# A fused attention and expert kernel: the second normalisation of blocks 2 and 3 moves from VectorE to ScalarE

## The chip, the cores and the metric

The kernel runs on one core of a Trainium2 chip. The metric is device time in microseconds (us) from launch to end, the median of several runs. The profile shows one execution, engine by engine: TensorE (PE, and PEld for its weight loads), VectorE (DVE), ScalarE (ACT), GpSimd (POOL) and SyncE (SP, which issues most DMAs).

## The reference

Eight images of 16 x 16 positions with 64 channels go through a convolutional attention (1x1 projections to 8 channels, softmax, projection back, residual), a layer normalisation and a self attention with residual, and a second normalisation with a layer of 16 experts of which each token takes the best two. Cut to what matters:

```
def _ln_t(v, eps=1e-05):
    m = jnp.mean(v, axis=-1, keepdims=True)
    s = jnp.var(v, axis=-1, keepdims=True)
    return (v - m) / jnp.sqrt(s + eps)

x = _L0_conv_ref(x, Wf, bf, Wg, bg, Wh, bh, Wo, bo, gamma)
t = _to_tokens(x)                        # 8 x 256 tokens of 64 channels
t = t + _L1_attn_ref(_ln_t(t))           # softmax(y y^T / 8) y
t = t + _L1_ffn_ref(_ln_t(t), gate_w, gate_b, w1, w2, w3)

# _L1_ffn_ref(z): gate = softmax(z gate_w + gate_b), the top two renormalised;
# for each of 16 experts: (silu(z w1) * (z w2)) w3, weighted by its gate and summed
```

The change concerns the inner `_ln_t(t)` of the last line, called z here.

## The kernel before

**Blocks and tiles.** The eight images are worked on in four blocks b = 0 to 3 of two images each. A block has 512 tokens, in T = 4 tiles of 128 tokens (one token per partition, 64 channels wide). Stage one runs all four blocks through the attentions. The expert phase then goes through 4 x 16 experts, block after block, and the last steps of stage one for later blocks are strewn in between.

**The second normalisation.** For a block, `bn2` and `var2` give mean and variance of the four tiles of `t2` into `mv` (mean in `mv[:, b, :, 0]`), `eps2` adds the epsilon on VectorE and lets POOL take the power -0.5 into `rstd` (128 x 4, semaphore `rstd2_ok`). `zc` subtracts the mean from `t2` into `tmp` for all four tiles in one instruction (128x256, L711), `z` multiplies by `rstd` into `ln` (128x256, L717) and raises `z_ok`. Then `zT` transposes `ln` on TensorE (L966; it waits for `z_ok`, and for `dT_ok` of the block before, since both use bank 7). ScalarE copies the upper part `zs` out of PSUM (L529), `z_lo` on VectorE makes the lower part, and `lg` gives the gate's products, from which `top`, `index`, `gap` and `route` make the weights `disp` of the experts. `rows` transposes them, ScalarE copies them to `dT` (L537), and SP writes them to DRAM and reads them back, spread over partitions, as `dd`.

**An expert.** TensorE fills an `h1` bank and an `h2` bank, two matmuls each (high and low half of the weights; L850). ScalarE makes `sil` = silu(h1) (L549, 128x512), VectorE makes `hid` = `sil` * h2 (L787; `hid` lies in the memory of `probs`, which is the name in the profile). There are two h1 banks, two h2 banks and two buffers `sil`, so that TensorE waits with h1 of an expert for `sil_ok` of the second before it, and with h2 for `hid_ok` of the second before it. After two experts, some time later, TensorE multiplies a pair of `hid` by `w3`, VectorE weighs the result by `dd` (`acc` or `xo`, L821) and POOL adds it up (L461).

**What sets the order.** Each engine runs its own list of instructions in order. The lists are all made by one walk through a plan written by hand, `PLAN`: a word such as `z2` is step z of block 2, and E is the next expert. A step that has a part on an engine stands in that engine's list where the plan has it. The lines that matter here:

```
... E lg1 E E lg_add1 E top1 E E E E index1 z2 gap1 E route1 E E E
rows1 E zT2 bn23 var23 z_lo2 E E lg2 lg_add2 E top2 E index2 gap2 E E eps23 E zc3 route2 E E z3
rows2 E E zT3 E z_lo3 E lg3 E lg_add3 E top3 E E E index3 E E gap3 E E route3 E ...
```

Engines meet only at semaphores. An engine that waits for one holds all that stands behind in its list.

Of the kernel before, what the change touches and what calls it, by code (L numbers as in the profile page):

```python
# [10 lines left out]
ALU = mybir.AluOpType  # L11
ACT = mybir.ActivationFunctionType
AX_X = mybir.AxisListType.X

P = 128
# [4 lines left out]
def conv_attn_moe_kernel(nc, x, Wf, bf, Wg, bg, Wh, bh, Wo, bo, gamma, gate_w, gate_b, w1, w2, w3, out):  # L20
# [15 lines left out]
    T = IPB * JT  # L36
    N = T * P
    BLOCKS = IMAGES // IPB
# [21 lines left out]
    with ExitStack() as ctx:  # L60
        def sb(name, shape, dt=F32):
            return ctx.enter_context(nc.sbuf_tensor(name, shape, dt))
# [4 lines left out]
        def sem(name):  # L67
            return ctx.enter_context(nc.semaphore(name))
# [41 lines left out]
        t2 = sb("t2", [P, BLOCKS, T, C])  # L110
        stats = sb("stats", [P, BLOCKS, T, 6])
        mv = sb("mv", [P, BLOCKS, T, 2])
        var_eps = sb("var_eps", [P, BLOCKS, T])
        rstd = sb("rstd", [P, BLOCKS, T])
        ln = sb("ln", [P, BLOCKS, JT, PAIR])
        yT = sb("yT", [P, BLOCKS, TOK])
        zs = sb("zs", [P, BLOCKS, N], F32R)
# [92 lines left out]
        ctx_ok = sem("ctx_ok")  # L210
        var2_ok = sem("var2_ok")
        z_ok = sem("z_ok")
        zs_ok = sem("zs_ok")
        lg_ok = sem("lg_ok")
        gap_ok = sem("gap_ok")
# [4 lines left out]
        rstd2_ok = sem("rstd2_ok")  # L220
# [37 lines left out]
        def tile_ln(b, t):  # L258

            return ln[:, b, t % JT, 1 + C * (t // JT):1 + C * (t // JT) + C]  # L260
# [209 lines left out]
        @block.scalar  # L470
        def _(act):

            for k, w in enumerate((Wf, Wg)):
                act.dma_start(w_stage[:, k * D:k * D + w.shape[1]], w).then_inc(wsmall_in, 16)
            def split(dst, src, done):

                nc.scalar.activation(dst[0:HALF], src[0:HALF], ACT.Copy).then_inc(done, 1)

            def attend(b, step):
                b0, b1 = bank[2 * b], bank[2 * b + 1]  # L480
                if step == "xT":
                    act.wait_ge(xT_ready, b + 1)
                    split(xs[:, b], b0, x_hi_ok)
                if step == "w_hi":

                    act.wait_ge(small_ok, 1)
                    nc.scalar.activation(small_hi, small[:], ACT.Copy).then_inc(small_hi_ok, 1)
                if step == "b_hi":

                    act.wait_ge(brow_in, 16 * 3)  # L490
                    act.wait_ge(bias_zeroed, 1)
                    nc.scalar.activation(bias_st[0:1], bias_row[:], ACT.Copy).then_inc(bias_hi_ok, 1)
                if step == "f":
                    act.wait_ge(f_ready, b + 1)
                    nc.scalar.activation(qs[0:HALF, b], b0[0:HALF], ACT.Identity,
                                         bias=f_bias[:, 0:1]).then_inc(f_hi_ok, 1)
                if step == "g":
                    act.wait_ge(g_ready, b + 1)
                    nc.scalar.activation(hi[:, b], b1[:], ACT.Copy).then_inc(g_hi_ok, 1)
                if step == "w12_hi":  # L500

                    es = slice(4 * b, 4 * b + 4)
                    act.wait_ge(w12_in[b], 16 * 4)
                    nc.scalar.activation(w12_hi[:, es, :], w12[:, es, :], ACT.Copy).then_inc(w12_hi_ok, 1)  # L504
                if step == "maxT":
                    act.wait_ge(rows_ready, b + 1)
                    split(xs[:, b], b0, nr_hi_ok)
                if step == "sT":

                    for i, src in enumerate((b1, b0)):  # L510
                        act.wait_ge(sT_ready[i], b + 1)
                        nc.scalar.activation(probs[:, b, i].rearrange("p m n -> p (m n)"), src[:],
                                             ACT.Exp).then_inc(e0_ok[i], 1)
                if step == "oT":
                    act.wait_ge(oT_ready, b + 1)
                    nc.scalar.activation(oT[:, b], b1[:, 0:TOK], ACT.Copy).then_inc(oT_ok, 1)
                if step == "yT":
                    act.wait_ge(yT_ready, b + 1)
                    nc.scalar.activation(yT[:, b], b1[:, 0:TOK], ACT.Copy).then_inc(yT_ok, 1)
                if step == "sc":  # L520

                    for i, src in enumerate((b0, b1)):
                        act.wait_ge(sc_ready[i], b + 1)
                        nc.scalar.activation(probs[:, b, i].rearrange("p m n -> p (m n)"), src[:], ACT.Exp,  # L524
                                             bias=score_bias[:, 0:1], scale=SCORE_SCALE).then_inc(e1_ok[i], 1)
                if step == "zT":
                    act.wait_ge(zT_ready, b + 1)
                    for i in range(IPB):
                        last = nc.scalar.activation(zs[0:HALF, b, img(i)], zT_bank[b][rows64(i), 0:TOK], ACT.Copy)  # L529
                    last.then_inc(z_hi_ok, 1)  # L530
                if step == "rows":

                    act.wait_ge(dT_ready, b + 1)
                    if b >= 2:

                        act.wait_ge(rows_out, 16 * (b - 1))
                    nc.scalar.activation(dT[:, b % 2, :], dT_bank[0:T * E, 0:P], ACT.Copy).then_inc(dT_ok, 1)  # L537

            def expert(b, e):
                act.wait_ge(h1_ready, nth(b, e))  # L540

                if nth(b, e) > 2:
                    act.wait_ge(hid_ok, nth(b, e - 2))
                if (b, e) == (BLOCKS - 1, E - 1):
                    for i in range(IPB):
                        nc.scalar.activation(sil[:, e % 2, img(i)], h1_bank[e % 2][:, img(i)],
                                             ACT.Silu).then_inc(sil_last_ok, 1)
                    return
                nc.scalar.activation(sil[:, e % 2, :], h1_bank[e % 2][:], ACT.Silu).then_inc(sil_ok, 1)  # L549

            walk(attend, expert, lambda b, p: None, lambda b: None)
            act.wait_ge(t3_last_ok, IPB)
            act.dma_start(out_view[:, IMAGES - 1], t3[:, (BLOCKS - 1) % 2, JT:T, :]).then_inc(stored[(BLOCKS - 1) % 2], 16)

        @block.vector
        def _(dve):
# [21 lines left out]
            for i in range(IPB):  # L578
                r = HALF * i + QUAD
                last = nc.vector.memset(wo_aug[r:r + 1, i, C:C + 1], 1.0)  # L580
# [42 lines left out]
            def attend(b, step):  # L623
# [10 lines left out]
                if step == "f_lo":  # L634
                    dve.wait_ge(f_hi_ok, b + 1)
                    nc.vector.scalar_tensor_tensor(out=qs[HALF:P, b], in0=b0[0:HALF], scalar=f_bias[:, 0:1],
                                                   in1=qs[0:HALF, b].bitcast(F32), op0=ALU.add,
                                                   op1=ALU.subtract).then_inc(fs_ok, 1)
                if step == "g_lo":
# [3 lines left out]
                                                   scalar=lo_odd[:, 0:1], in1=b1[:], op0=ALU.mult,  # L643
                                                   op1=ALU.add).then_inc(gs_ok, 1)
# [48 lines left out]
                if step in ("bn1", "bn2"):  # L693
                    src, ready = (t1, o0_ok) if step == "bn1" else (t2, ctx_ok)
                    dve.wait_ge(ready, b + 1)
                    for t in range(T):
                        last = nc.vector.bn_stats(stats[:, b, t, :], src[:, b, t, :])
                    did(last, b, step)
                if step in ("var1", "var2"):
                    after(b, "bn1" if step == "var1" else "bn2")  # L700
                    for t in range(T):
                        last = nc.vector.bn_aggr(mv[:, b, t, :], stats[:, b, t, :])
                    did(last, b, step)
                if step in ("eps1", "eps2"):
                    prior, done = ("var1", var1_ok) if step == "eps1" else ("var2", var2_ok)
                    after(b, prior)
                    nc.vector.tensor_tensor(var_eps[:, b], mv[:, b, :, 1], one_eps[:, 1], ALU.add).then_inc(done, 1)  # L707
                if step in ("yc", "zc"):

                    after(b, "var1" if step == "yc" else "var2")  # L710
                    did(nc.vector.tensor_tensor(tmp[:, b], (t1 if step == "yc" else t2)[:, b], over(mv[:, b, :, 0], C),  # L711
                                                ALU.subtract), b, step)
# [6 lines left out]
                if step == "z_lo":  # L719
                    dve.wait_ge(z_hi_ok, b + 1)  # L720
                    for i in range(IPB):
                        last = nc.vector.tensor_tensor(zs[HALF:P, b, img(i)], zT_bank[b][rows64(i), 0:TOK],
                                                       zs[0:HALF, b, img(i)].bitcast(F32), ALU.subtract)
# [9 lines left out]
                if step == "top":  # L733

                    dve.wait_ge(lg_ok, b + 1)
                    for t in range(b * T, b * T + T):
                        last = nc.vector.max(top_v[:, t, :], lg[:, t, :])
                    did(last, b, step)
                if step == "index":
                    after(b, "top")  # L740
                    for t in range(b * T, b * T + T):
                        last = nc.vector.max_index(top_i[:, t, :], top_v[:, t, :], lg[:, t, :])
# [105 lines left out]
        def _(pe):  # L848
# [16 lines left out]
            def attend(b, step):  # L865
                b0, b1 = bank[2 * b], bank[2 * b + 1]
                if step == "xT":
                    pe.wait_ge(x_in[b], 16)
                    for t in range(T):
                        last = nc.tensor.transpose(b0[0:HALF, col(t)], x_sb[:, b * T + t, :], ident[:])  # L870
# [87 lines left out]
                                          ln[:, b, k, c0:c0 + C + 1], k == 0, k == JT - 1)  # L958
                    last.then_inc(ctx_ready, 1)
                if step == "zT":  # L960
                    pe.wait_ge(z_ok, b + 1)
                    if b >= 1:

                        pe.wait_ge(dT_ok, b)
                    for j in range(JT):
                        last = nc.tensor.transpose(zT_bank[b][:, col(j)], ln[:, b, j, 1:1 + IPB * C], ident[:])  # L966
                    last.then_inc(zT_ready, 1)
# [138 lines left out]
```

## Time and profile before

| | us |
| --- | --- |
| median of 3 runs | 155.35 (155.31 to 155.59) |
| the profiled execution | 155.52 |
| its span, first to last instruction | 153.7 |
| TensorE busy | 142.2 |
| VectorE busy | 122.0 |
| ScalarE busy | 70.5 |
| POOL busy | 57.3 |

The profiled execution lasts 1.8 us longer than its span, for what lies around it. The clock granted to TensorE is full throughout. Matmuls are pipelined: a record's length overlaps with the next, so that their starts tell more than their lengths. In lists in order of time, the number in brackets is how long the engine stood idle before the instruction, and who released it.

### The profile page before, as it was taken

To read this page: it belongs to the slowest core of one execution; us is meant where nothing else is said; L and a number is where in the kernel's file an instruction comes from. 1 tells how busy PE (TensorE), PEld (TensorE's weight loads), DVE (VectorE), ACT (ScalarE), POOL (GpSimd) and SP (SyncE) were. 2 spreads that over 40 slices of the span, in tenths; PEclk is the share of its full clock that TensorE was granted. 3 is DMA by queue.
4 is the path that set the end of the run, shared out by engine and by line. 5 is a ranking of instruction groups with operands and counts; after the bars stand their busy time and mean duration, and the time that the engine had idled before them with its cause. 6 is when DMAs were issued, how large, how long until landed. Compare 5 with 4: busy or idle time off the path is not lost.

```text
span 153.7 us, 2391 instructions
## 1 busy us (share of the span) xinstructions
PE 142.2 (93%) x724; PEld 92.4 (60%) x724; DVE 122.0 (79%) x383; ACT 70.5 (46%) x125; POOL 57.3 (37%) x55
## 2 busy tenths in 40 slices
PE   6697687999979998999999999999999999999993
PEld 4465575777859874654655736556455475474452
DVE  6589998889577899789989898796697765865683
ACT  3577666536376471633643327244343362342220
POOL 4001984053230502065183447335433453333540
PEclk9999999999999999999999999999999999999999
DMA  2236680000000029910039900797000079601001
GB/s 71 71 90 199 197 201 4 0 0 0 4 0 0 0 54 243 237 30 0 0 87 233 229 11 9 196 231 154 0 0 4 11 200 231 151 0 36 2 0 38
DMA packets 14378, 12.39 MB, mean 81 GB/s; under 512 B 3868, under 2 KB 10268, under 8 KB 14364
## 3 DMA queue, kind: packets, MB, share of 16 engines
q1 hardware_dynamic: 14060, 12.15, 33.4%
q8 instruction: 6, 0.10, 0.3%
q10 hardware_dynamic: 304, 0.07, 0.2%
q14 instruction: 8, 0.07, 0.1%
HBM read 11.56 MB, written 0.66 MB: 79 GB/s over the span
## 4 chain that ended last, share of the span: by engine, by line
PE 53%; DVE 4%; issue 2%; ACT 1%; DVEq 0%
PE bank L850 52%; DVE probs L787 1%; DVE xo L821 1%; ACT sil L549 1%; PE bank L1076 1%; DVE sil L799 1%; DVE probs L777 0%; PE bank L966 0%; DVE sil L795 0%; DVE tmp L840 0%; PE bank L993 0%; DVE t L829 0%; DVEq L784 0%; DVE t L842 0%; DVEq L817 0%
## 5 line engine op out<-in xcount | busy, mean ns | idle before, releaser
L549 ACT ACTIVATE sil<-bank 128x512 f32<-128x512 f32 x63 | 37.8, 599 | 54.6 <-PE bank L850 53.1
L787 DVE TENSOR_TENSOR probs<-sil,bank 128x512 f32<-128x512 f32 x63 | 42.3, 681 | 16.7 <-ACT sil L549 16.5
L850 PE MATMUL bank<-zs,w_hi 128*128 128x512 f32 x128 | 54.0, 422 | 0.5 <-DVE probs L787 0.5
L850 PE MATMUL bank<-zs,w_lo 128*128 128x512 f32 x128 | 50.6, 396 | 0.0
L461 POOL TENSOR_TENSOR acc<-acc,xo 128x512 f32<-128x512 f32 x26 | 33.6, 1292 | 45.5 <-DVE xo L821 45.0
L850 PEld LDWEIGHTS bank<-zs,w_hi 128*128 128x128 f32 x128 | 24.1, 188 | 18.5 <-issue 10.5
L850 PE MATMUL bank<-probs,w_sb 128*64 128x512 f32 (+1 forms) x132 | 31.1, 592 | 0.0
L850 PEld LDWEIGHTS bank<-zs,w_lo 128*128 128x128 f32 x128 | 24.2, 189 | 4.1
L821 DVE TENSOR_TENSOR xo<-bank,dd 128x512 f32<-128x512 f32 x27 | 18.4, 684 | 0.8 <-PE bank L850 0.8
L850 PEld LDWEIGHTS bank<-probs,w_sb 128*64 128x64 f32 x132 | 8.2, 136 | 15.1 <-issue 12.8
L441 POOL TENSOR_TENSOR w_lo<-dd,w_hi 128x1024 fp32r<-128x1024 f32 x4 | 9.4, 2358 | 13.0 <-ACT w_hi L504 13.0
L446 POOL TENSOR_TENSOR rstd<-var_eps,pow_half 128x4 f32<-128x4 f32 x4 | 4.4, 1099 | 11.9 <-DVE var_eps L707 11.9
L450 POOL TENSOR_TENSOR rstd<-var_eps,pow_half 128x4 f32<-128x4 f32 x4 | 4.3, 1079 | 11.1 <-DVE var_eps L707 11.1
L850 PEld LDWEIGHTS bank<-ln,probs 128*128 128x128 f32 x64 | 7.5, 192 | 0.4 <-ACT probs L524 0.3
L850 PE MATMUL bank<-ln,probs 128*128 128x65 f32 x64 | 7.6, 274 | 0.0
L454 POOL TENSOR_TENSOR e<-euler,gap 128x4 f32<-128x4 f32 x4 | 4.1, 1016 | 9.3 <-DVE gap L746 9.3
L850 PE MATMUL bank<-xs,small_hl 128*64 128x512 f32 (+1 forms) x16 | 4.9, 405 | 1.5 <-DVE small_hl L610 1.5
L524 ACT ACTIVATE probs<-bank,score_bias 128x512 f32<-128x512 f32 x8 | 4.8, 689 | 1.6 <-PE bank L850 1.6
L621 DVE TENSOR_TENSOR xs<-bank,xs 64x512 fp32r<-64x512 f32 x8 | 5.3, 680 | 0.2
L504 ACT ACTIVATE w_hi<-dd 128x1024 fp32r<-128x1024 f32 x4 | 4.2, 1053 | 2.5 <-DMA dd<-in_L_ffn_w_dram 2.5
L850 PE MATMUL bank<-ks,qs 128*128 128x256 f32 x16 | 4.4, 307 | 1.0 <-DVE xs L621 1.0
L850 PE MATMUL bank<-probs,v_sb 128*64 128x256 f32 x32 | 5.3, 392 | 0.0
(124 smaller groups left out, 166.4 us busy)
## 6 DMA issues: line engine op xcount, KB each, us to landing
dd<-dispatch_rows SPq DMA_DIRECT2D x32, 256.0 KB, 5.4
dd<-in_L_ffn_w_dram SPq DMA_DIRECT2D x16, 128.0 KB, 2.8
x_sb<-in_x_dram SPq DMA_DIRECT2D x4, 128.0 KB, 2.3
w_sb<-in_L_ffn_w_dram SPq DMA_DIRECT2D x1, 512.0 KB, 4.5
out_dram<-t SPq DMA_DIRECT2D x7, 64.0 KB, 6.2
dispatch_rows<-dT SPq DMA_DIRECT2D x4, 32.0 KB
out_dram<-t ACTq DMA_DIRECT2D x1, 64.0 KB, 1.6
f_bias<-in_L_conv_bf_dram SPq DMA_DIRECT2D x2, 0.0 KB
```

What stands on the lines that cost most here:

```text
L441: nc.gpsimd.tensor_tensor(w12_lo[:, es, :], w12[:, es, :], w12_hi[:, es, :].bitcast(F32), ALU.subtract).then_inc(w12_ok, 1)
L446: nc.gpsimd.tensor_tensor(rstd[:, b], var_eps[:, b], pow_half[:], ALU.pow).then_inc(rstd1_ok, 1)
L450: nc.gpsimd.tensor_tensor(rstd[:, b], var_eps[:, b], pow_half[:], ALU.pow).then_inc(rstd2_ok, 1)
L454: nc.gpsimd.tensor_tensor(e2[:, tiles(b)], euler[:], gap[:, tiles(b)], ALU.pow).then_inc(e2_ok, 1)
L461: nc.gpsimd.tensor_tensor(acc[:, b % 2], acc[:, b % 2], xo[:, p % 2, :], ALU.add).then_inc(acc_ok, 1)
L504: nc.scalar.activation(w12_hi[:, es, :], w12[:, es, :], ACT.Copy).then_inc(w12_hi_ok, 1)
L524: nc.scalar.activation(probs[:, b, i].rearrange("p m n -> p (m n)"), src[:], ACT.Exp, bias=score_bias[:, 0:1], scale=SCORE_SCALE).then_inc ...
L549: nc.scalar.activation(sil[:, e % 2, :], h1_bank[e % 2][:], ACT.Silu).then_inc(sil_ok, 1)
L621: return nc.vector.tensor_tensor(dst, src[0:HALF], upper[0:HALF].bitcast(F32), ALU.subtract)
L787: nc.vector.tensor_tensor(hid[:, e % HIDS, :], sil[:, e % 2, :], h2_bank[e % 2][:], ALU.mult).then_inc(hid_ok, 1)
L821: nc.vector.tensor_tensor(dst, o_bank[p % 2][:], dd[:, b % 2, p, :], ALU.mult).then_inc(xo_ok, 1)
L850: return nc.tensor.matmul(out_, lhsT, rhs, start=start, stop=stop)
```

## The change

For blocks 2 and 3, VectorE no longer makes z. At the place of `z` it makes one small tile, `z_shift` = -mean * rstd (128 x 4, one number for each token), and raises `z_shift_ok`; the step `zc` does nothing. At the place of `z` in its own list, ScalarE waits for `z_shift_ok` and writes the four tiles of `ln` as rstd * t2 + z_shift, one ACTIVATE of 128x64 for each, with `rstd` as the scale and `z_shift` as the bias of each partition; the last raises `z_act_ok`. `zT` on TensorE waits for that in place of `z_ok`. Blocks 0 and 1 stay as they are. The plan is not changed.

```diff
+        z_shift = sb("z_shift", [P, BLOCKS, T])
...
+        z_shift_ok = sem("z_shift_ok")
+        z_act_ok = sem("z_act_ok")
...
@@ scalar, attend
+                if step == "z" and b >= 2:
+
+                    act.wait_ge(z_shift_ok, b - 1)
+                    for t in range(T):
+                        last = nc.scalar.activation(tile_ln(b, t), t2[:, b, t, :], ACT.Identity,
+                                                    bias=z_shift[:, b, t:t + 1], scale=rstd[:, b, t:t + 1])
+                    last.then_inc(z_act_ok, 1)
...
@@ vector, attend
+                if step == "zc" and b >= 2:
+                    return
+                if step == "z" and b >= 2:
+                    dve.wait_ge(rstd2_ok, b + 1)
+                    nc.vector.scalar_tensor_tensor(out=z_shift[:, b], in0=mv[:, b, :, 0], scalar=-1.0, in1=rstd[:, b],
+                                                   op0=ALU.mult, op1=ALU.mult).then_inc(z_shift_ok, 1)
+                    return
...
@@ tensor, attend
-                    pe.wait_ge(z_ok, b + 1)
+                    if b < 2:
+                        pe.wait_ge(z_ok, b + 1)
+                    else:
+                        pe.wait_ge(z_act_ok, b - 1)
```

How the lists of the engines change, by the built programs (line numbers of each kernel's own; no time is in them). ScalarE in the expert phase, from the fourth expert of block 0 on (`sil` an expert's silu, `zs` the copies after a transposition zT, `dT` the copy of the weights' rows), before:

```order
L549 ACTIVATE sil<-bank 128x512 x3
L529 ACTIVATE zs<-bank 64x256 x2
L549 ACTIVATE sil<-bank 128x512 x13
L537 ACTIVATE dT<-bank 64x128
L549 ACTIVATE sil<-bank 128x512
L529 ACTIVATE zs<-bank 64x256 x2
L549 ACTIVATE sil<-bank 128x512 x9
L537 ACTIVATE dT<-bank 64x128
L549 ACTIVATE sil<-bank 128x512 x2
L529 ACTIVATE zs<-bank 64x256 x2
```

and now:

```order
L559 ACTIVATE sil<-bank 128x512 x3
L539 ACTIVATE zs<-bank 64x256 x2
L559 ACTIVATE sil<-bank 128x512 x9
L533 ACTIVATE ln<-t,z_shift,rstd 128x64 x4
L559 ACTIVATE sil<-bank 128x512 x4
L547 ACTIVATE dT<-bank 64x128
L559 ACTIVATE sil<-bank 128x512
L539 ACTIVATE zs<-bank 64x256 x2
L559 ACTIVATE sil<-bank 128x512 x9
L533 ACTIVATE ln<-t,z_shift,rstd 128x64 x4
L547 ACTIVATE dT<-bank 64x128
L559 ACTIVATE sil<-bank 128x512 x2
```

The thirteen `sil` between two other copies are parted into nine and four by z2, and z3 stands right ahead of the copy `dT`. Counted from the first expert, z2 comes after `sil` 14 and z3 after `sil` 28, if the first is `sil` 0.

VectorE around z2 (`probs` is `hid`; MAX_INDEX, gap, top_v and top_i belong to the routing of block 1), with the semaphores that each waits for, before:

```order
L821 TENSOR_TENSOR xo<-bank,dd 128x512 [waits acc_ok,o_ready]
L787 TENSOR_TENSOR probs<-sil,bank 128x512 [waits o_ready,h2_ready,sil_ok]
L742 MAX_INDEX top_i<-top_v,lg 128x8 [waits dve_step]
L742 MAX_INDEX top_i<-top_v,lg 128x8 x3
L717 TENSOR_TENSOR ln<-tmp,rstd 128x2x128 [waits dve_step,rstd2_ok]
L746 TENSOR_TENSOR gap<-top_v 128x4
L749 CAST top_f<-top_i 128x8 [waits dve_step]
L787 TENSOR_TENSOR probs<-sil,bank 128x512 [waits o_ready,h2_ready,sil_ok]
```

and now:

```order
L838 TENSOR_TENSOR xo<-bank,dd 128x512 [waits acc_ok,o_ready]
L804 TENSOR_TENSOR probs<-sil,bank 128x512 [waits o_ready,h2_ready,sil_ok]
L759 MAX_INDEX top_i<-top_v,lg 128x8 [waits dve_step]
L759 MAX_INDEX top_i<-top_v,lg 128x8 x3
L722 SCALAR_TENSOR_TENSOR z_shift<-mv,rstd 128x4 [waits rstd2_ok]
L763 TENSOR_TENSOR gap<-top_v 128x4
L766 CAST top_f<-top_i 128x8 [waits dve_step]
L804 TENSOR_TENSOR probs<-sil,bank 128x512 [waits o_ready,h2_ready,sil_ok]
```

The `z_shift` stands where z stood, behind the `hid` of expert 14 and the four searches, and ahead of the `hid` of expert 15.

## Rows read from the trace of the kernel before

**Rows 1.** The page: busy time by engine, and the chain's shares of the span

```profile
PE 142.2 (93%) x724; PEld 92.4 (60%) x724; DVE 122.0 (79%) x383; ACT 70.5 (46%) x125; POOL 57.3 (37%) x55
...
PE 53%; DVE 4%; issue 2%; ACT 1%; DVEq 0%
```

**Rows 2.** Waits: engine, line <- whom it waited for: us in total, times, longest

```profile
PEld bank L850 <- DVE probs L787: 3.1, 8, 0.6
```

**Rows 3.** Groups by line: out<-in, shapes xcount | busy us, mean ns | idle before

```profile
L537 ACT ACTIVATE dT<-bank 64x128 f32<-64x128 f32 x4 | 1.1, 272 | 0.1
L516 ACT ACTIVATE oT<-bank 128x256 f32<-128x256 f32 x4 | 1.5, 385 | 3.9 <-PE bank L850 3.9
L492 ACT ACTIVATE bias_st<-bias_row 1x128 fp32r<-1x128 f32 x1 | 0.3, 308 | 1.2 <-DMA f_bias<-in_L_conv_bf_dram 1.2
L524 ACT ACTIVATE probs<-bank,score_bias 128x512 f32<-128x512 f32 x8 | 4.8, 689 | 1.6 <-PE bank L850 1.6
L512 ACT ACTIVATE probs<-bank 128x512 f32<-128x512 f32 x8 | 4.3, 592 | 1.4 <-PE bank L850 1.4
L707 DVE TENSOR_TENSOR var_eps<-mv,one_eps 128x4 f32<-128x4 f32 x8 | 1.2, 151 | 0.0
L711 DVE TENSOR_TENSOR tmp<-t,mv 128x256 f32<-128x256 f32 x8 | 3.3, 414 | 0.0
```

**Rows 4.** In order of time around z2: start us, us, engine, line, [idle before <-releaser]

```profile
62.19 0.69 DVE L787 TENSOR_TENSOR probs<-sil,bank 128x512 f32<-128x512 f32 x1 [0.84 <-ACT sil L549]
...
70.19 0.60 ACT L549 ACTIVATE sil<-bank 128x512 f32<-128x512 f32 x1 [0.34 <-PE bank L850]
...
71.33 0.54 DVE L717 TENSOR_TENSOR ln<-tmp,rstd 128x256 f32<-128x256 f32 x1
...
71.95 0.67 DVE L787 TENSOR_TENSOR probs<-sil,bank 128x512 f32<-128x512 f32 x1
...
72.55 0.34 DVE L754 TENSOR_TENSOR hot<-iota_e,top_f 128x64 f32<-128x64 f32 x2
...
73.08 0.16 DVE L758 TENSOR_TENSOR pden<-e,one_eps 128x4 f32<-128x4 f32 x1 [0.19 <-POOL e L454]
73.19 0.60 ACT L549 ACTIVATE sil<-bank 128x512 f32<-128x512 f32 x1 [2.40 <-PE bank L850]
...
74.10 1.34 DVE L787 TENSOR_TENSOR probs<-sil,bank 128x512 f32<-128x512 f32 x2
...
74.83 0.19 PEld L850 LDWEIGHTS bank<-zs,w_hi 128*128 128x128 f32 x1 [0.25 <-DVE probs L787]
```

**Rows 5.** In order of time around z3, to the second half of expert 31

```profile
92.41 0.60 ACT L549 ACTIVATE sil<-bank 128x512 f32<-128x512 f32 x1 [2.66 <-PE bank L850]
...
92.99 0.27 ACT L537 ACTIVATE dT<-bank 64x128 f32<-64x128 f32 x1
...
93.05 0.69 DVE L787 TENSOR_TENSOR probs<-sil,bank 128x512 f32<-128x512 f32 x1 [0.50 <-ACT sil L549]
...
93.65 0.68 DVE L821 TENSOR_TENSOR xo<-bank,dd 128x512 f32<-128x512 f32 x1
...
94.25 0.42 DVE L717 TENSOR_TENSOR ln<-tmp,rstd 128x256 f32<-128x256 f32 x1
...
94.72 0.44 PE L966 MATMUL bank<-ident,ln 128*128 128x128 f32 x2
...
94.92 0.48 PE L850 MATMUL bank<-zs,w_hi 128*128 128x512 f32 x1
...
95.47 0.40 PE L850 MATMUL bank<-zs,w_hi 128*128 128x512 f32 x1
```

**Rows 6.** ScalarE in order of time, four Exps with a bias in a row

```profile
37.04 2.42 ACT L524 ACTIVATE probs<-bank,score_bias 128x512 f32<-128x512 f32 x4 [0.67 <-PE bank L850]
```

**Rows 7.** In order of time, a sil that waits for VectorE's product

```profile
88.38 0.68 DVE L787 TENSOR_TENSOR probs<-sil,bank 128x512 f32<-128x512 f32 x1
...
89.15 0.60 ACT L549 ACTIVATE sil<-bank 128x512 f32<-128x512 f32 x1 [0.50 <-DVE probs L787]
```

## The prediction

> **What bounds the kernel now.** I read the page's busy times first, then the chain that ended last, then the waits, and last the order in time around the two places that change. TensorE is busy 93% of the span, VectorE 79%, ScalarE 46%, and the chain is TensorE for more than half of the span [rows 1]. So a microsecond is lost or won only where TensorE stands still. In the expert phase it stands for VectorE's product hid (tile probs) at 8 places, 3.1 us together, 0.6 at most [rows 2]. I number the experts n = 16 b + e. For each n TensorE fills an h1 bank and an h2 bank, ScalarE makes sil from h1, VectorE makes hid from sil and h2. h1 of n+2 waits for sil n, h2 of n+2 waits for hid n. ScalarE's half is therefore idle, but not free: each sil stands on the ring that feeds TensorE.
>
> **Where the new work goes.** On every engine the plan sets the place, and each engine takes its instructions in that order. On ScalarE z2 lands between sil 14 and sil 15, and z3 between sil 28 and the copy dT of rows2. Its first instruction waits for z_shift, which VectorE makes where it made z before: behind hid 14 and four index searches for block 2, behind hid 28 and a product xo for block 3. In the trace of before ScalarE is at these places well ahead of VectorE, so it would stop there, with sil 15, and with dT, sil 29, sil 30 and the copies zs, queued behind it.
>
> **Prices.** Removed from VectorE, per block: zc, 0.41 us [rows 3], and z, 0.54 us in block 2 and 0.42 in block 3 [rows 4, 5]. Added: one z_shift of 128x4. The nearest row is the sum of the same shape, 0.15 us [rows 3]; the ceiling is z's own 0.42. I take 0.15, since the shape is the same.
>
> Added to ScalarE, per block: four ACTIVATEs of 128x64 with two operands per partition. No row shows one. Width: 128 columns out of PSUM take 0.272 us, 256 take 0.385 [rows 3], so 64 fewer than 128 save 0.056, which gives 0.216; the one copy from SBUF to SBUF of 128 columns, on one partition, took 0.308 [rows 3], which gives 0.252 for 64. I take the middle, 0.234. Operands: Exp with a bias per partition took 0.689, Exp without one 0.592 [rows 3], so 0.097 each, 0.194 for two: 0.43 us for one ACTIVATE. Overlap: four Exps of 0.689 took 2.42 together [rows 6], which is (2.42 - 0.69) / 3 = 0.577 from start to start, 0.11 less than one lasts. Four in a row: 3 x 0.32 + 0.43 = 1.38 us. Cheap end: only one operand is paid, on the smaller base (0.313; steps of 0.203): 0.92. Dear end: 0.272 as base, both operands, no overlap: 4 x 0.466 = 1.86. I stay at 1.38, whose parts all come from near rows.
>
> The Trainium skill has a price for this form, which no run so far shows: by "ScalarE: Activation LUTs", section "What ACT_TABLE_LOAD costs", an ACTIVATE takes 186 ns and 0.833 ns a column, each pointer operand adds about 93 ns and neighbours overlap by about 93. Estimated from that page, four of 64 columns would take 1.42 us, and the sum below would be 0.08 higher. The same page's "Rules for kernel authors" gives plain products and sums to VectorE rather than to ScalarE, which speaks against this move: here it is 0.83 to 0.95 us on VectorE against about 1.4 on ScalarE.
>
> Handing over: VectorE's end at 89.06 (88.38 + 0.68) let ScalarE start at 89.15 [rows 7], 0.09 later; ScalarE's end at 93.01 let VectorE start at 93.05 [rows 5], 0.04 later; TensorE's next weights start 0.05 after a hid (74.10 + 0.68, then 74.83) [rows 4].
>
> **Block 2, z2.** Sil 14 ends at 69.85 (0.34 before sil 15 starts at 70.19) [rows 4]. VectorE reaches z2 at 71.33: it is bound there by the products in front of it, and what zc2 gives back was long ago lost in a wait of 0.84 at 62.19 [rows 4]. So the stop lasts from 69.85 to 71.33 + 0.15 + 0.09 = 71.57. The four end at 72.95, sil 15 at 73.55 instead of 70.79. Hid 15 starts at 73.59 instead of 71.95. Behind it stand route1 and hid 16. From hid 15 to the first comparison 0.60 passes, from there to hid 16 1.55, of which 0.19 is a wait for POOL that goes [rows 4], since gap1 comes earlier. Hid 16 starts at 73.59 + 0.60 + 1.36 = 75.55 instead of 74.10. TensorE already waits for just this hid, 0.25 at 74.83 [rows 4], with h2 of expert 18. So it loses the whole difference: **+1.45 us**. The wait for sil 15 itself (h1 of expert 17) ends earlier, at 73.60, and is covered by this one. ScalarE's 2.40 us of idle before sil 16 [rows 4] don't cover the stop, as the stop stands in front of sil 15.
>
> **Block 3, z3.** Sil 28 ends at 93.01 [rows 5]. VectorE reaches z3 at 94.25, after hid 28, which waited for sil 28, and xo at 93.65; so zc3's 0.41 is lost in the 0.50 of idle ahead of hid 28 [rows 5]. Stop until 94.25 + 0.15 + 0.09 = 94.49, the four until 95.87, dT (0.27) until 96.14, sil 29 until 96.74 (0.60). Before, the z of VectorE released the transposes zT3 at 94.72 [rows 5]. Now they wait for z_act_ok, and since zT3 waits for dT too, until 96.19. Then h1 of expert 31 waits for sil 29 until 96.79 (94.92 before), and its h2 for hid 29, which runs from 96.78 to 97.46: TensorE goes on at 97.51 instead of 95.47 [rows 5]. These waits follow each other and only the last counts: **+2.04 us**. Sil 30, the copies zs and z_lo3 come later by the same two microseconds and find TensorE two microseconds later.
>
> **The rest.** eps and POOL's power are the same as before, and so are all DMAs; the row store of block 2 goes out about 3 us later with its dT, and its loads are wanted first by the products of block 2, which the plan puts ten experts of TensorE further on, so I cost it at nothing; were that cover gone, it would be those 3 us. z_ok for blocks 0 and 1, and all of stage one, stay. The built program has no further table load for Identity.
>
> **Sum.** 1.45 + 2.04 = 3.49 us. On the profiled execution of 155.52 us (span 153.7, 1.8 around it) that is 159.0; on the median of the runs, 155.35, it is **158.8**.
>
> **Rivals.**
> (a) The four, or the shift, are dearer: at 1.86 each block loses 0.48 more, 159.8; with a shift of 0.42 another 0.5. For it: an unseen form, in SBUF at both ends. Against: the overlap in rows 6.
> (b) The loss is regained: VectorE is rid of 0.41 + 0.41 + 0.54 + 0.42 - 0.30 = 1.5 us, and TensorE has up to 3.1 of waits for it [rows 2]. If all of the 1.5 came off such waits later: 157.3. Against: both freed stretches lie ahead of a VectorE that then waits for ScalarE (0.84 and 0.50), and the later waits hang on sils that move along with TensorE.
> (c) The stop doesn't happen, and the kernel is not slower. Place: the wait for z_shift. It decides by whether VectorE has made the shift by 69.85 and 93.01. For it: its inputs are ready long before. Then z2 is done at 71.23 and sil 15 at 71.83, in time for hid 15, and the 0.25 at 74.83 may go. In block 3, hid 29 would let h2 go at 93.01 + 1.38 + 0.27 + 0.60 + 0.04 + 0.68 + 0.05 = 96.03, 0.56 late: 155.7 in all; with fours of 0.92 it is 0.10 late and the sum -0.15: 155.2. It breaks even with fours of 1.07. Against: the order puts the shift behind products that end later.
>
> **How the numbers follow.** Forecast 0.82, (a) beyond my high end 0.06, (b) 0.08, (c) 0.04. The fours' own bounds give 3.49 - 0.92 to 3.49 + 0.96, 157.9 to 159.8; a part of (b) and of a dearer shift stretches that to 157.6 and 159.9. A change of under 0.2% (0.3 us) can't be told from none here. Only (c) ends there or below: faster 0.02, same 0.02, slower 0.96.
>
> **What would show it.** Right: ScalarE idle for about 1.7 and 1.5 us before its four, with VectorE as the releaser; four in about 1.4; hid 16 about 1.5 us after where it stood; TensorE waiting for dT, sil and hid in a row around zT3; no stretch after expert 33 that is longer or shorter than before. Wrong: fours that start right behind sil 14 or 28, or TensorE's waits for hid after 100 us that shrink.

## The result and the profile after

The changed kernel takes 159.16 us (median of 10 runs, the least 158.62) against 155.46 for the kernel before (10 runs, the least 155.20); the ratio is 1.024, 95% interval 1.0193 to 1.0287, so it is slower by 3.0 to 4.5 us. The profiled execution of the changed kernel took 160.14 us with a span of 157.5. In some executions of every kernel here, the one before too, the granted clock falls for a while in stage one or at the first experts, ahead of everything that the change touches, and what follows then comes up to 5 us later (0.6 in this one), so the readings below go by stretches inside the expert phase rather than by ends.

The page of the changed kernel, busy time and shares of the chain, to lay beside [rows 1]:

```profile
PE 146.7 (93%) x724; PEld 95.3 (61%) x724; DVE 121.3 (77%) x381; ACT 72.9 (46%) x133; POOL 57.1 (36%) x55
...
PE 48%; DVE 7%; ACT 3%; issue 2%; DVEq 0%; ACTq 0%
```

VectorE's page shows 0.7 us less: z and zc of two blocks are 1.8 less, the two shifts 0.4 more, and small differences in other work make up the rest. ScalarE has 2.4 more, and the chain has moved from TensorE to the two: 7% and 3% of the span where 4% and 1% stood.

Its waits (engine, line, whom it waited for: us in total, times, longest); the second line answers to [rows 2]:

```profile
ACT ln L533 <- DVE z_shift L722: 3.2, 2, 1.8
...
PEld bank L867 <- DVE probs L804: 4.9, 10, 1.1
...
PE bank L986 <- ACT dT L547: 1.4, 1, 1.4
```

ScalarE stops twice for VectorE's shift, 3.2 us together, and TensorE now waits for the copy dT ahead of the transposes zT3.

The new instructions, groups by line of the changed kernel:

```profile
L533 ACT ACTIVATE ln<-t,z_shift,rstd 128x64 f32<-128x64 f32 x8 | 2.9, 429 | 3.2 <-DVE z_shift L722 3.2
...
L722 DVE SCALAR_TENSOR_TENSOR z_shift<-mv,rstd 128x4 f32<-128x4 f32 x2 | 0.4, 211 | 0.0
```

In order of time around z2, for [rows 4]; here the changed kernel is 0.61 us late from stage one (sil 14 starts at 69.86, before at 69.25):

```profile
69.86 0.60 ACT L559 ACTIVATE sil<-bank 128x512 f32<-128x512 f32 x1 [0.33 <-PE bank L867]
...
71.95 0.27 DVE L722 SCALAR_TENSOR_TENSOR z_shift<-mv,rstd 128x4 f32<-128x4 f32 x1
...
72.25 1.43 ACT L533 ACTIVATE ln<-t,z_shift,rstd 128x64 f32<-128x64 f32 x4 [1.79 <-DVE z_shift L722]
...
73.59 1.05 ACT L559 ACTIVATE sil<-bank 128x512 f32<-128x512 f32 x2
...
74.20 0.69 DVE L804 TENSOR_TENSOR probs<-sil,bank 128x512 f32<-128x512 f32 x1 [1.83 <-ACT sil L559]
74.22 0.19 PEld L867 LDWEIGHTS bank<-zs,w_hi 128*128 128x128 f32 x1 [0.43 <-ACT sil L559]
...
74.94 0.19 PEld L867 LDWEIGHTS bank<-zs,w_hi 128*128 128x128 f32 x1 [0.42 <-DVE probs L804]
...
76.08 1.28 DVE L804 TENSOR_TENSOR probs<-sil,bank 128x512 f32<-128x512 f32 x2
...
76.82 0.50 PE L867 MATMUL bank<-zs,w_hi 128*128 128x512 f32 x1 [0.69 <-DVE probs L804]
```

One reads the chain downwards: the stop, the four ACTIVATEs, sil 15, hid 15, the routing of block 1, hid 16, TensorE. On the way TensorE's weight loads also wait for sil 15 at 74.22 and for hid 15 at 74.94; these waits follow each other, and the last one sets what is lost. And around z3, for [rows 5], where the changed kernel is 1.98 late at sil 28:

```profile
94.39 0.60 ACT L559 ACTIVATE sil<-bank 128x512 f32<-128x512 f32 x1 [2.66 <-PE bank L867]
...
96.23 0.15 DVE L722 SCALAR_TENSOR_TENSOR z_shift<-mv,rstd 128x4 f32<-128x4 f32 x1
...
96.42 1.43 ACT L533 ACTIVATE ln<-t,z_shift,rstd 128x64 f32<-128x64 f32 x4 [1.43 <-DVE z_shift L722]
...
97.75 0.25 ACT L547 ACTIVATE dT<-bank 64x128 f32<-64x128 f32 x1
97.91 1.06 ACT L559 ACTIVATE sil<-bank 128x512 f32<-128x512 f32 x2
...
98.15 0.41 PE L986 MATMUL bank<-ident,ln 128*128 128x128 f32 x2 [1.35 <-ACT dT L547]
98.52 1.29 DVE L804 TENSOR_TENSOR probs<-sil,bank 128x512 f32<-128x512 f32 x2 [2.14 <-ACT sil L559]
98.54 0.19 PEld L867 LDWEIGHTS bank<-zs,w_hi 128*128 128x128 f32 x1 [0.22 <-ACT sil L559]
...
99.26 0.19 PEld L867 LDWEIGHTS bank<-zs,w_hi 128*128 128x128 f32 x1 [0.42 <-DVE probs L804]
```

TensorE stands three times in a row: for dT at 98.15, for sil 29 at 98.54 (h1 of expert 31), for hid 29 at 99.26 (its h2).

### The profile page after: what moved, and what is told of

It is laid out like the page before. It is cut to its first block, busy times and chain, and to the rows that moved or that the text cites. A ratio compares the mean times of both kernels' runs of the same rounds, so it can differ in the third digit from the quotient of the medians.

```text
span 157.5 us, 2395 instructions
## 1 busy us (share of the span) xinstructions
PE 146.7 (93%) x724; PEld 95.3 (61%) x724; DVE 121.3 (77%) x381; ACT 72.9 (46%) x133; POOL 57.1 (36%) x55
## 4 chain that ended last, share of the span: by engine, by line
PE 48%; DVE 7%; ACT 3%; issue 2%; DVEq 0%; ACTq 0%
PE bank L867 47%; DVE probs L804 2%; DVE xo L838 1%; ACT ln L533 1%; ACT sil L559 1%; PE bank L1096 1%; DVE sil L816 1%; PE bank L986 0%; DVE probs L794 0%; DVE sil L812 0%; DVE top_i L759 0%; DVE t L701 0%; DVE tmp L857 0%; PE bank L1013 0%; DVE t L846 0%
## 5 line engine op out<-in xcount | busy, mean ns | idle before, releaser
L867 PE MATMUL bank<-ks,qs 128*128 128x256 f32 x16 | 5.0, 338 | 0.4 <-DVE xs L631 0.4
L867 PE MATMUL bank<-qs,ks 128*128 128x256 f32 x16 | 4.0, 404 | 1.5 <-DVE v_sb L667 1.5
L480 ACT ACTIVATE xs<-bank 64x512 fp32r<-64x512 f32 x8 | 4.5, 586 | 1.9 <-PE bank L887 1.4
```

Source lines behind the costliest of these rows:

```text
L867: return nc.tensor.matmul(out_, lhsT, rhs, start=start, stop=stop)
```

## The experiments

To compare runs apart from stage one I take the distance between the starts of two silu: sil 14 to sil 19 holds z2, sil 28 to sil 36 holds z3, and two stretches hold neither. The last column runs from sil 36 to the start of VectorE's last instruction. In us, from each run's trace:

| kernel | sil 14 to 19 (z2) | 19 to 28 | 28 to 36 (z3) | 36 to VectorE's last |
| --- | --- | --- | --- | --- |
| before | 6.93 | 16.23 | 12.55 | 46.41 |
| changed | 8.31 | 16.22 | 14.40 | 46.41 |
| z2 only | 8.31 | 16.20 | 12.51 | 46.39 |
| z3 only | 6.91 | 16.20 | 14.41 | 46.40 |
| shift early | 6.84 | 16.22 | 12.87 | 46.40 |
| four done twice | 9.63 | 16.21 | 16.88 | 46.39 |
| relief only | 6.84 | 16.22 | 12.40 | 46.42 |
| dT first | 8.31 | 16.22 | 14.26 | 46.39 |
| plain copies | 7.57 | 16.24 | 13.68 | 46.39 |
| idle places | 6.85 | 16.27 | 12.34 | 46.39 |

z2 costs 1.38 us and z3 1.85, 3.23 together, and the two stretches outside are the same in all rows within 0.07. Seven of the changed kernel's twelve executions have a span of 156.8 or 156.9, 3.2 longer than the 153.7 of the kernel before. The rest of the 3.7 between the medians lies outside these stretches, in part ahead of sil 14 (0.6 in the profiled execution), in part outside the span (1.8 to 2.8 us in single executions of the changed kernel, 1.8 in that trace of before); what makes it is not shown.

My theory was that of the prediction: ScalarE stops at its place in the list, and what stands behind it there is late one to one. The rivals were that the ACTIVATEs' own work is the cost, and that VectorE's relief counts.

**One block at a time.** In each, the conditions on b name one block in the lists of all three engines, and the counts waited for go with it; one of the lines:

```diff
-                if step == "z" and b >= 2:
+                if step == "z" and b == 2:
```

> Only block 2 is moved to ScalarE; block 3 is as before. The theory (ScalarE stops at its place in the list until VectorE makes the shift, then the four ACTIVATEs, and every sil behind them is late): +1.4 us over the kernel before (1.37 in the trace of the changed kernel), all of it as one wait of TensorE for the hid of expert 16, and nothing regained after it. Rival 1 (the two blocks share one cause, such as a later place that is upset by both): less than 0.5 or the whole 3.2. Rival 2 (VectorE's relief gives part back later): under 1.0.

> Only block 3 is moved; block 2 is as before. The theory: +1.85 us, in three steps around the transposes zT3: 1.4 to 1.5 at zT3 (waits for z_act_ok and for the copy dT behind it), 1.65 at h1 of expert 31 (waits for sil 29), 1.8 at its h2 (waits for hid 29). With the run that moves block 2 alone it must add up to the change, 3.2. Rival 1: the sum of the two is far from 3.2. Rival 2 (relief): under 1.3.

Measured: 156.70 us with block 2 alone, ratio 1.0119 (0.9971 to 1.0266), and 157.32 with block 3 alone, 1.0121 (1.0077 to 1.0165). The first interval is too wide to say much; the table does: +1.38 in z2's stretch and nothing elsewhere, +1.86 in z3's and nothing elsewhere. The two causes are separate, each sits in its own stretch, and they add up to the change. One step of the first expectation does not hold: TensorE does not lose the time in one wait for hid 16 but in three that follow each other (sil 15, hid 15, hid 16), as in the rows of the changed kernel above.

**The shift made early.** VectorE makes the shift at new words zh2 and zh3 of the plan; ScalarE keeps its places:

```diff
-            zT1 E var22 z_lo1 ctx_add3 eps22 zc2 E lg1 E E lg_add1 E top1 E E E E index1 z2 gap1 E route1 E E E
-            rows1 E zT2 bn23 var23 z_lo2 E E lg2 lg_add2 E top2 E index2 gap2 E E eps23 E zc3 route2 E E z3
+            zT1 E var22 z_lo1 ctx_add3 eps22 zc2 E lg1 E zh2 E lg_add1 E top1 E E E E index1 z2 gap1 E route1 E E E
+            rows1 E zT2 bn23 var23 z_lo2 E E lg2 lg_add2 E top2 E index2 gap2 E E eps23 E zc3 route2 zh3 E E z3
...
-                if step == "zc" and b >= 2:
+                if step in ("zc", "z") and b >= 2:
                     return
-                if step == "z" and b >= 2:
+                if step == "zh":
                     dve.wait_ge(rstd2_ok, b + 1)
```

> Both blocks on ScalarE as in the change, at the same place in its list, but VectorE makes the shift earlier: for block 2 behind the hid of expert 8, for block 3 behind route2. The four ACTIVATEs then find the shift ready. The theory (the stop is the larger part, the work itself is mostly hidden): +0.2 us over the kernel before, 0 to 0.5; block 2 costs nothing, block 3 some 0.4 at h2 of expert 31. Rival (the four ACTIVATEs are the cost, stop or no stop): two fours of 1.43 stay on the path, +2.5 to +2.9.

Measured: 155.92, ratio 1.0026 (1.0014 to 1.0038): 0.4 us over the kernel before where the change costs 3.7. ScalarE in order of time around z2 and z3, and the weight load that waits behind z3, in that run (5 us late at sil 14; its granted clock is full from 58.2 us on):

```profile
74.25 0.60 ACT L559 ACTIVATE sil<-bank 128x512 f32<-128x512 f32 x1 [0.34 <-PE bank L867]
74.75 1.42 ACT L533 ACTIVATE ln<-t,z_shift,rstd 128x64 f32<-128x64 f32 x4
...
97.31 0.60 ACT L559 ACTIVATE sil<-bank 128x512 f32<-128x512 f32 x1 [2.67 <-PE bank L867]
97.81 1.43 ACT L533 ACTIVATE ln<-t,z_shift,rstd 128x64 f32<-128x64 f32 x4
...
100.65 0.19 PEld L867 LDWEIGHTS bank<-zs,w_hi 128*128 128x128 f32 x1 [0.42 <-DVE probs L804]
```

The four start right behind the sil ahead of them, with no idle time, and are as long as before. In z2's stretch nothing is lost any more (6.84), in z3's 0.32, at h2 of expert 31. So the same work at the same place costs less than a tenth once nobody is waited for: it is the stop that pushes the work onto the path.

**The four done twice.** The first four write to a tile `z_dump` that nobody reads:

```diff
-                    for t in range(T):
-                        last = nc.scalar.activation(tile_ln(b, t), t2[:, b, t, :], ACT.Identity,
+                    for k in range(2 * T):
+                        t = k % T
+                        dst = z_dump[:, b - 2, t, :] if k < T else tile_ln(b, t)
+                        last = nc.scalar.activation(dst, t2[:, b, t, :], ACT.Identity,
...
```

> The changed kernel with the four ACTIVATEs of each block done twice, the first four into a tile that nobody reads. The theory (what stands behind the stop is on the path one to one): each block is later by four more steps of 0.335 us, +1.34, so +2.7 in all over the changed kernel, about 6.1 over the kernel before. Rival (the work runs under other waits, only the stop counts): less than +0.7 over the changed kernel.

Measured: 163.17, ratio 1.0488 (1.0417 to 1.0558). z2's stretch grew by 1.32 over the changed kernel, as expected one to one; z3's by 2.48, which is 1.2 more than in block 2, so that both grew by 3.8 where 2.7 was expected. From sil 28 to the transposes zT3 it is 5.09 us where the changed kernel has 3.76, which is 1.33, again one to one. The rest, 1.14, lies behind: from zT3 to sil 36 it is 11.78 where the changed kernel has 10.64. TensorE's own row at zT3, and the busy time there in stretches of 2 us, of PE, PEld, VectorE, ScalarE and POOL (the granted clock, in parts of 2.4 GHz, is the third number from the end):

```profile
100.11 0.62 PE L989 MATMUL bank<-ident,ln 128*128 128x128 f32 x2 [2.68 <-ACT dT L550]
```

```profile
97.00:99.00 2.00, 0.43 (x2) 0.00 (x0) 0.01 (x1) 1.95 (x6) 1.27 (x1) 1.00 0.00 0
99.00:101.00 2.00, 0.89 (x3) 0.74 (x4) 0.52 (x1) 2.00 (x7) 0.00 (x0) 0.79 0.00 0
101.00:103.00 2.00, 2.00 (x6) 0.91 (x6) 1.09 (x3) 1.18 (x3) 0.00 (x0) 0.50 0.06 16
103.00:105.00 2.00, 2.00 (x9) 0.48 (x6) 1.17 (x3) 0.00 (x0) 0.08 (x1) 0.85 0.75 209
```

After standing for 2.68 us, TensorE was granted half its clock, 1.2 GHz, for some 3.4 us (0.8, 2.0 and 0.6 us of the last three stretches, worked out from their clocks). In the changed kernel it stood there for 1.35 and kept 2.4 GHz. That the lower clock is what the 1.14 us are is the likely reading; no run parts the two.

**VectorE's relief alone.** ScalarE's step (the condition on b) does nothing, and zT waits for the shift:

```diff
-                if step == "z" and b >= 2:
+                if step == "z" and b >= 9:
...
-                        pe.wait_ge(z_act_ok, b - 1)
+                        pe.wait_ge(z_shift_ok, b - 1)
```

> VectorE's side of the change alone: no zc and z for blocks 2 and 3 on VectorE, only the shift, and nothing on ScalarE; TensorE's zT waits for the shift. Left out: the second normalisation of blocks 2 and 3 (what zT transposes there is the first one's). The theory: VectorE's 1.5 us of work less is worth next to nothing, -0.1 against the kernel before, 0 to -0.3 (the wait of 0.25 for hid 16). Rival (TensorE's waits for VectorE hold the kernel): -0.6 to -1.5.

Measured: 155.44, ratio 0.9988 (0.9973 to 1.0003). The stretches give 0.09 in z2 and 0.15 in z3. The 1.4 us that VectorE is spared (1.8 less, two shifts 0.4 more) are worth a quarter of a microsecond at most. The rival that VectorE's relief counts falls.

**dT ahead of z3.** Two words of the plan change places, which moves nothing but ScalarE's copy:

```diff
-            rows1 E zT2 bn23 var23 z_lo2 E E lg2 lg_add2 E top2 E index2 gap2 E E eps23 E zc3 route2 E E z3
-            rows2 E E zT3 E z_lo3 E lg3 E lg_add3 E top3 E E E index3 E E gap3 E E route3 E E E E E rows3 E E E
+            rows1 E zT2 bn23 var23 z_lo2 E E lg2 lg_add2 E top2 E index2 gap2 E E eps23 E zc3 route2 E E rows2
+            z3 E E zT3 E z_lo3 E lg3 E lg_add3 E top3 E E E index3 E E gap3 E E route3 E E E E E rows3 E E E
```

> The changed kernel with one pair of words of the plan exchanged, so that ScalarE copies dT of rows2 before it stops for z3; VectorE and TensorE keep their order. The theory (everything behind the stop in ScalarE's list is late one to one): the copy, 0.15 to 0.25 with its overlap, leaves the path, -0.2 against the changed kernel, so about +3.2 over the kernel before. Rival (only zT3's wait for the four counts): no change, +3.4.

Measured: 159.25, ratio 1.0222 (1.0179 to 1.0266); by the times this can't be told from the changed kernel. z3's stretch went from 14.40 to 14.26: the copy's 0.14 left the path and nothing else, a hundredth less than the least that I gave.

**Plain copies.** The ACTIVATEs lose their two operands, and with them the function is Copy in place of Identity:

```diff
-                        last = nc.scalar.activation(tile_ln(b, t), t2[:, b, t, :], ACT.Identity,
-                                                    bias=z_shift[:, b, t:t + 1], scale=rstd[:, b, t:t + 1])
+                        last = nc.scalar.activation(tile_ln(b, t), t2[:, b, t, :], ACT.Copy)
```

> The changed kernel with the four ACTIVATEs as plain copies, without scale and bias per partition. Left out: the second normalisation's arithmetic for blocks 2 and 3. It prices the two operands by themselves. By the rows of Exp with and without a bias, 0.097 each: one lasts 0.24 instead of 0.43, and if a step is 0.19 shorter too, four take 0.14 x 3 + 0.24 = 0.66 instead of 1.43: -0.77 for each block, -1.5 over the two. If the operands are read under the instruction before and cost nothing in a row, a step stays near 0.335 and four take 1.2: -0.2 for each block, -0.4.

The group by line, and the four in order of time at z2, of that run:

```profile
L533 ACT ACTIVATE ln<-t 128x64 f32<-128x64 f32 x8 | 1.4, 246 | 3.2 <-DVE z_shift L721 3.2
```

```profile
71.63 0.70 ACT L533 ACTIVATE ln<-t 128x64 f32<-128x64 f32 x4 [1.79 <-DVE z_shift L721]
```

One lasts 0.246 instead of 0.429, and four 0.70 instead of 1.43: two operands (with the other function, which this run doesn't part from them) cost 0.183 in one instruction, and the step from one to the next falls from (1.43 - 0.43) / 3 = 0.33 to (0.70 - 0.25) / 3 = 0.15, by as much. They are paid in full in a row. Both stretches shrank by just what the four did: 0.74 and 0.72. By its stretches the run is 1.46 faster than the changed kernel; its times (median 161.37, least 158.00, ratio 1.0405, 1.0317 to 1.0494) lie too far apart to show that.

**ScalarE's idle places.** The shift early as above (the diff is against that kernel), and ScalarE's four at a word za, behind sil 15 and behind sil 27:

```diff
-            zT1 E var22 z_lo1 ctx_add3 eps22 zc2 E lg1 E zh2 E lg_add1 E top1 E E E E index1 z2 gap1 E route1 E E E
-            rows1 E zT2 bn23 var23 z_lo2 E E lg2 lg_add2 E top2 E index2 gap2 E E eps23 E zc3 route2 zh3 E E z3
+            zT1 E var22 z_lo1 ctx_add3 eps22 zc2 E lg1 E zh2 E lg_add1 E top1 E E E E index1 z2 gap1 E za2 route1 E E E
+            rows1 E zT2 bn23 var23 z_lo2 E E lg2 lg_add2 E top2 E index2 gap2 E E eps23 E zc3 route2 zh3 E za3 E z3
...
-                if step == "z" and b >= 2:
+                if step == "za":
```

> Shift early as in the run with the early shift, and ScalarE's four ACTIVATEs moved to places where it idles: for block 2 behind sil 15, for block 3 behind sil 27. The theory: nothing of ScalarE's is on the path any more; -0.1 us against the kernel before, -0.3 to +0.1, the most being TensorE's wait of 0.25 for hid 16. Rival (relief: VectorE's 1.5 us less work shortens TensorE's waits for it): -0.6 to -1.5.

Measured: 155.37, ratio 0.9983 (0.9956 to 1.0009), which is the relief alone with the work done. ScalarE at both places in that run, with the sil behind each:

```profile
70.68 1.42 ACT L533 ACTIVATE ln<-t,z_shift,rstd 128x64 f32<-128x64 f32 x4
73.19 0.60 ACT L559 ACTIVATE sil<-bank 128x512 f32<-128x512 f32 x1 [1.08 <-PE bank L867]
...
91.03 1.44 ACT L533 ACTIVATE ln<-t,z_shift,rstd 128x64 f32<-128x64 f32 x4 [1.37 <-DVE z_shift L722]
92.37 0.57 ACT L559 ACTIVATE sil<-bank 128x512 f32<-128x512 f32 x1
```

At the second place ScalarE still waits 1.37 us for the shift, and it costs next to nothing: sil 28 starts 3.31 us after sil 27 (92.37 and 89.06), before it was 3.26 (92.41 and 89.15), since TensorE has no bank ready for it earlier. A wait for VectorE hurts by what is queued behind it.

**Where VectorE's time does count.** VectorE alone runs the two sums that finish a block one expert later, so that they stand behind hid 25, 41 and 57; once on the kernel with idle places, once on the kernel before:

```diff
-        def walk(attend, expert, pair, finish, apart=0, held={}):
+        def walk(attend, expert, pair, finish, apart=0, held={}, fold_late=FOLD_LATE):
...
-                k = n - (E - 1) - LATE - 1 - FOLD_LATE
+                k = n - (E - 1) - LATE - 1 - fold_late
...
-            walk(attend, hidden, weigh, finish, apart=1, held=HELD)
+            walk(attend, hidden, weigh, finish, apart=1, held=HELD, fold_late=FOLD_LATE + 1)
```

> The kernel with z at ScalarE's idle places, and on VectorE alone the two sums that finish a block (tmp, t) one expert later in its list, behind the hid of experts 25, 41 and 57 instead of ahead of it. It asks where VectorE's time would have counted. The theory (a freed or moved microsecond of VectorE counts only where TensorE waits for that very instruction, here 0.59, 0.60 and about 0.55 us at these three hids): -1.7 us against the kernel before, most of it; 153.7. Rival (the two sums hold the next hid as long as they held this one): 0 to -0.3.

> The kernel before with the same two sums one expert later on VectorE, and z where it was. The theory: -1.6 us, some 0.1 less than with z on ScalarE's idle places, since VectorE's 1.5 us of z and zc are on no path. Rival (with z on VectorE it is too full for the later place, and the change at last pays): -0.5 or less here, against -1.7 with z moved.

Measured: 154.82, ratio 0.9942 (0.9913 to 0.9971), and 154.64, ratio 0.9951 (0.9919 to 0.9984): both beat both kernels, and neither clearly the other. From sil 8 to the start of VectorE's last instruction the traces give 1.24 and 1.12 us less than before; the medians give 0.73 and 0.91 against 155.55 for the kernel before in the same series. The expected 1.7 and 1.6 are not reached.

The size was off. At the second and third place (sil 40 to 44 and 56 to 60) it is 6.23 us in both kernels where it was 6.66: 0.43 each, not 0.60 and 0.55. The expected sizes were the waits of TensorE's weight loads, and part of such a wait ran under a matmul still in flight. In the trace of before, at the first place:

```profile
88.56 0.40 PE L850 MATMUL bank<-zs,w_lo 128*128 128x512 f32 x1
...
89.11 0.19 PEld L850 LDWEIGHTS bank<-zs,w_hi 128*128 128x128 f32 x1 [0.59 <-DVE probs L787]
```

At the first place, sil 24 to 28, the kernel before goes from 6.66 to 6.25, but the next four experts take 0.12 more. With the idle places it is 6.89, where it was 6.70 without the later sums, and 0.22 comes back in the next four experts. ScalarE in the run with idle places and later sums:

```profile
95.94 1.44 ACT L533 ACTIVATE ln<-t,z_shift,rstd 128x64 f32<-128x64 f32 x4 [1.72 <-DVE z_shift L722]
97.28 0.57 ACT L559 ACTIVATE sil<-bank 128x512 f32<-128x512 f32 x1
```

The shift now comes 1.72 us after ScalarE is free for it, and sil 28 stands behind the four: the place is no longer quite idle. The rival that the next hid is held instead falls at the second and third place; at the first hardly any gain is left in the run with idle places. The rival that only the moved z makes room for the later sums falls, as the kernel before gains as well.

## Why the prediction was right, and which sizes were off

The forecast of 158.8 with a range of 157.6 to 159.9 held 159.16. By the stretches the change costs 3.23 us where the sum had 3.49; the medians are 3.70 apart. That the forecast lies so near the median is in part luck: the sum was 0.26 too high, and some 0.5 of the medians' difference lies outside the stretches that the change lengthens.

- **Where the work lands, and the stop.** Shown. ScalarE waited 1.79 and 1.43 us for z_shift; the shift began at 71.95 - 0.61 = 71.34 and 96.23 - 1.98 = 94.25, where I had 71.33 and 94.25. With the shift made early, so that there is no stop, 3.0 of the 3.2 us are gone.
- **The price of four.** 1.43 us against 1.38; one 0.429 against 0.43. That this price is on the path one to one behind the stop is shown by the doubled four (1.32 in block 2, 1.33 as far as zT3 in block 3) and by the plain copies. By the Trainium skill, page "ScalarE: Activation LUTs", section "What ACT_TABLE_LOAD costs", the estimate for four was 1.42; this trace agrees, and also with the 93 ns that the page gives for an operand: 0.183 for two.
- **The shift.** 0.15 in block 3 as taken; 0.27 in block 2, 0.12 more than taken and within the bound of 0.42.
- **Block 2.** 1.38 against 1.45. Hid 15 came at 74.20 - 0.61 = 73.59, to the hundredth, but by luck: the shift and the four were 0.17 dearer, and the two handovers and an overlap of the four with sil 15 gave as much back. The routing behind it was 0.08 shorter than I had it (1.28 from the first comparison to hid 16), which is what the sum was off by here.
- **Block 3.** 1.85 against 2.04, the term that was off most. I let instructions overlap inside the four and not at their ends, which is where the sum went wrong by 0.19: dT began 0.10 ahead of the four's end, sil 29 0.09 ahead of dT's, and hid 29 came at 98.52 - 1.98 = 96.54 instead of 96.78. The order of the three waits (dT, sil 29, hid 29) was as said.
- **Regained later, rival (b).** Not so: both stretches outside are unchanged, and the relief alone is worth 0.24 in its stretches, where the rival had up to 1.5. The 3.1 us of waits that stood for it [rows 2] are those of the weight loads, and they overstate what TensorE can win: the later sums won 0.43 where such a wait was 0.60.
- **No stop, rival (c).** Priced at +0.31 for the case that VectorE is ahead; the run that makes it so shows -0.09 + 0.32 = +0.23.

## What to carry to other kernels

An engine that is idle for half the time is not free at a given place in its list: before moving work there, look at which engine it would wait for, and at what is queued behind it for the engine that bounds. Make what it waits for early, and put the work in front of an instruction that has nothing to do yet; here that turned a loss of 3.2 us into none. Such a place stays idle only as long as the other engines keep their times, as the last runs show. And time taken off a second engine counts only at the instruction for which the first one waits: 1.4 us of relief gave 0.2, two sums of each of three blocks, moved by one expert, gave 1.1.

## What was not expected of the hardware

TensorE's clock: in the run with the doubled four, after 2.68 us without work, the granted clock fell from 2.4 to 1.2 GHz for some 3.4 us, and the stretch of block 3 grew by 1.2 us more than the one of block 2; after the changed kernel's 1.35 it stayed, and no run stands for any length between these two in the expert phase. The Trainium skill, page "TensorE: Matmul & The Clock Gate", section "What's actually happening", has a gate that sets the clock by how busy TensorE was of late, and the trace of that run agrees. The length of one stand doesn't settle it: in the run with the shift made early the clock fell to 1.2 GHz at 48 us for 10 us, and TensorE had stood for no more than 1.1 us there, as it did in the kernel before without a fall.
